# VectorE's order of work in the slots of the first attention: both lanes' reciprocals, then both lanes' row maxima, then the splits

**Trace summary.** One profiled execution on the slowest core, in us unless ns is written; L12 is line 12 of the kernel. 1 busy time (PEld: TensorE's weight loads), 2 busy tenths in 40 slices (PEclk: granted clock), 3 DMA queues, 4 the chain that ended last, 5 costly groups with the idle time before them and its releaser, 6 DMA issues.

```text
span 423.8 us, 9034 instructions; the slowest of 8 cores (420.7 to 423.8 us)
## 1 busy us (share of the span) xinstructions
PE 383.0 (90%) x2868; PEld 283.0 (67%) x2868; DVE 248.0 (59%) x985; ACT 267.1 (63%) x692; POOL 196.2 (46%) x315
## 2 busy tenths in 40 slices
PE   1599998999999999999899757999999999996996
PEld 1466665566656655666788735887787877864885
DVE  1866744543554445430358776877686776834684
ACT  1368987988888888884036432676575675662364
POOL 1623433433343434441000339999799798640000
PEclk9999999999999999999999996999999999998699
DMA  7710000000000000000000028203000000000001
GB/s 168 208 39 2 0 2 2 1 2 0 2 2 1 3 2 0 2 1 2 2 0 2 1 57 183 61 23 79 2 3 2 1 3 1 2 2 2 1 2 50
DMA packets 10990, 9.68 MB, mean 23 GB/s; under 512 B 2336, under 2 KB 8384, under 8 KB 10944
## 3 DMA queue, kind: packets, MB, share of 16 engines
q1 hardware_dynamic: 9600, 8.25, 8.0%
q10 hardware_dynamic: 1344, 0.85, 0.8%
HBM read 4.38 MB, written 0.52 MB: 12 GB/s over the span
## 4 chain that ended last, share of the span: by engine, by line
PE 72%; DVE 7%; ACT 7%; issue 6%; POOL 5%; DMA 2%; SPq 0%; DVEq 0%; POOLq 0%; ACTq 0%
PE R L1192 13%; PE O L1078 9%; PE R L1181 7%; PE R L1113 7%; PE O L1156 7%; PE R L1098 7%; ACT units L555 4%; PE O L970 3%; PE O L1143 3%; PE O L972 2%; PE O L971 2%; POOL units L419 2%; DMA tokens<-in 2%; PE O L1008 2%; PE R L970 2%
## 5 line engine op out<-in xcount | busy, mean ns | idle before, releaser
L419 POOL TENSOR_SCALAR units<-units,inverse_sum 128x128 f32<-128x128 f32 (+3 forms) x128 | 67.8, 535 | 107.7 <-DVE inverse_sum L816 107.7
L825 DVE CUSTOM_DVE_ANT_0 units<-R,causal 128x128 f32<-128x128 f32 (+3 forms) x128 | 61.3, 480 | 82.0 <-issue 71.2
L582 ACT ACTIVATE probs_t<-R 128x512 f32<-128x512 f32 x128 | 75.5, 600 | 51.9 <-PE R L1192 46.4
L879 DVE CUSTOM_DVE_ANT_0 units<-R,decay 128x512 f32<-128x512 f32 x128 | 85.6, 691 | 34.8 <-issue 29.7
L428 POOL TENSOR_SCALAR units<-units,max_b 128x512 f32<-128x512 f32 x128 | 87.7, 703 | 16.0 <-DVE max_b L879 15.7
L1192 PE MATMUL R<-ident,units 128*128 128x128 f32 x512 | 77.7, 275 | 1.8 <-DVE max_b L879 1.4
L555 ACT ACTIVATE units<-units,neg_max 128x128 f32<-128x128 f32 (+3 forms) x128 | 72.9, 570 | 5.0 <-DVE neg_max L825 5.0
L1192 PEld LDWEIGHTS R<-ident,units 128*128 128x128 f32 x512 | 63.2, 142 | 12.6 <-issue 4.4
L1181 PE MATMUL R<-k_pad,parts 128*128 128x512 f32 x128 | 62.2, 493 | 4.3 <-POOL k_pad L409 4.3
L547 ACT ACTIVATE probs_t<-R 128x128 f32<-128x128 f32 (+3 forms) x128 | 55.7, 440 | 4.3 <-PE R L1113 4.3
L1113 PE MATMUL R<-ident,units 128*128 128x128 f32 x320 | 53.8, 288 | 4.8 <-POOL units L419 2.7
(11 more groups left out here) (135 smaller groups left out, 557.9 us busy)
## 6 DMA issues: line engine op xcount, KB each, us to landing
parts<-heads_a SPq DMA_DIRECT2D x32, 128.0 KB, 2.4
heads_a<-in SPq DMA_DIRECT2D x2, 512.0 KB, 9.2
tokens<-in SPq DMA_DIRECT2D x2, 256.0 KB, 6.8
probs_t<-in ACTq DMA_DIRECT2D x2, 256.0 KB, 6.7
probs_t<-in SPq DMA_DIRECT2D x2, 256.0 KB, 9.4
wo_sb<-in SPq DMA_DIRECT2D x1, 512.0 KB, 10.6
out<-tokens SPq DMA_DIRECT2D x4, 128.0 KB, 1.9
decay<-in SPq DMA_DIRECT2D x1, 448.0 KB, 6.7
```

The source lines that it names most:

```text
L419: nc.gpsimd.tensor_scalar(probs_a[l][:, m % P_SLOTS[A], 0:cols], probs_a[l][:, m % P_SLOTS[A], 0:cols], inverse_sum[l][:, m:m + 1], 1.0, A ...
L582: nc.scalar.activation(probs_tb[l][:, t // 2 % PT_SLOTS_B, :, P * (i % 2):P * (i % 2) + P], turned_bank(l, B, t)[:, :].rearrange("p (j q) ...
L825: nc.vector.tensor_tensor_reduce(out=probs_a[l][:, n % P_SLOTS[A], 0:cols], in0=scores_bank(l, n)[:, 0:cols], in1=causal[:, SEQ - cols:SEQ ...
L879: nc.vector.tensor_tensor_reduce(out=logits_b[l][:, e % P_SLOTS[B], :], in0=scores_bank(l, e)[:, :], in1=decay[:, first:first + SEQ], scal ...
```

**Timings so far.**

| what | before |
|---|---|
| time, median of 3 runs (lowest to highest) | 426.25 us (425.09 to 426.47) |
| time of the profiled execution | 425.79 us |
| its span, slowest core | 423.8 us |
| spans of the 8 cores | 420.7 to 423.8 us |
| TensorE matmul busy | 383.0 us (90%) |
| VectorE busy | 248.0 us (59%) |
| ScalarE busy | 267.1 us (63%) |
| GpSimd busy | 196.2 us (46%) |
| row maxima of the first attention, VectorE | 128 of 480 ns on average |

**Reference program.**

```python
q = (x @ Wq).reshape(B, S, H, dk)          # H = 16 heads, dk = 64
k = (x @ Wk).reshape(B, S, H, dk)
v = (x @ Wv).reshape(B, S, H, dv)
scores = jnp.einsum('bqhd,bkhd->bhqk', q / math.sqrt(dk), k)
scores = scores + jnp.where(causal, 0.0, -jnp.inf).astype(scores.dtype)
attn = jax.nn.softmax(scores, axis=-1)
out = jnp.einsum('bhqk,bkhd->bqhd', attn, v).reshape(B, S, H * dv)
return x + out @ Wo
```

**Change tried.** VectorE's step of a slot is cut into four functions, and where both lanes are in the first attention, each function is done for both lanes before the next. VectorE's `run` now gets a `both_a`, as TensorE's does. In the slots in which only one lane is in this stage the order stays.

```diff
-            def step_a(l, n):
+            def prepare_a(l, n):
...
                 if (l, n) == (0, PREPARE_B_AT):
                     prepare_b()
+
+            def invert_sum(l, n):
                 m = n - 2
                 if 0 <= m < UNITS:
 
                     dve.wait_ge(exp_ready[l], m + 1)
                     nc.vector.reciprocal(inverse_sum[l][:, m:m + 1], row_sum[l][:, m:m + 1]).then_inc(inverse_ready[l], 1)
+
+            def mask_and_maximum(l, n):
                 if n < UNITS:
...
+
+            def part_a(l, n):
                 if n % TILES == 1 and n // TILES + 2 < HEADS_A:
                     split_part(l, n // TILES + 2)
+
+            def step_a(l, n):
+                prepare_a(l, n)
+                invert_sum(l, n)
+                mask_and_maximum(l, n)
+                part_a(l, n)
+
+            def both_a(n):
+                for l in LANES:
+                    prepare_a(l, n[l])
+                for l in LANES:
+                    invert_sum(l, n[l])
+                for l in LANES:
+                    mask_and_maximum(l, n[l])
+                for l in LANES:
+                    part_a(l, n[l])
...
-            run(head_a, step_a, tail_a, head_b, step_b, tail_b)
+            run(head_a, step_a, tail_a, head_b, step_b, tail_b, both_a)
```

**Estimate beforehand.** TensorE was taken to bound the first attention, working 38.43 of 40 us; 1.5 us of its waits for GpSimd's scaling could return, so 426.25 less 1.5 is 424.8 us, 8 times in 10 between 422.4 and 426.9.

**Effect.** The edit saved 0.9% of the run time.

| what | before | after |
|---|---|---|
| time, median | 426.33 us (4 runs) | 422.19 us |
| ratio of the times | | 0.991 (95%: 0.9886 to 0.9933) |
| span of the profiled execution, slowest core | 423.8 us | 420.3 us |
| scores of the first attention, start of the first to start of the last weight load | 24.6 to 192.8 us | 24.9 to 189.3 us |
| from the start of the output projection to the end of the span | 196.8 to 423.8 = 227.0 us | 193.4 to 420.3 = 226.9 us |

The kernel became 0.9% faster. All of the gain lies in the first attention: what follows it takes 227.0 us before and 226.9 after.

A forecast was written before the change was run, and what follows sets the result against it.

The forecast's parts named there:

- the slot that the forecast counted on: First attention, slot of 512 columns: TensorE idles 0.26 us before the transposes at 112.96; some 0.2 us comes back.
- such waits for GpSimd's scaling are few: 1.8 us in 7 places: First attention: TensorE's waits for the scaling, 1.8 us in 155 us, 2.0 us scaled to the stage; 1.5 us can return.
- the ceiling: First attention: TensorE's idle time, 1.57 us per 40 us, is the most that freeing TensorE earlier can return.
- in the other slots the scaling comes sooner but TensorE has work: First attention, other slots: scaling comes up to some us sooner, but TensorE gains nothing.
- What was forecast for the slot of 512 columns: Transposes start near 112.75 instead of 112.96, once scaling leaves the chain; some 0.2 of 0.26 us comes back.
- The risk that was named: Lane 0's maximum waits for lane 1's exponential and a reciprocal; 0.1 us in each of 68 slots, near 430 us.

**Why the prediction was too small.**

**The main cause, by measurement.** In one slot of four VectorE also splits a projected part; call it the split slot. Before, VectorE did lane 0's reciprocal, maximum (0.43 us) and split (0.69 us) there, and only then lane 1's reciprocal; GpSimd's scaling of 512 columns (0.70 us) waited for that reciprocal and TensorE's transposes for the scaling, 0.34 us each time, 11 times in full and once by half. With the new order in the split slots alone the kernel took 422.36 us, and with the new order in all other slots 425.97, where the kernel before took 425.99 beside them; the whole change made 422.19 us of 426.33. Either half of the change was enough: with only the reciprocals moved ahead it took 421.91 us, with only the splits moved back 422.71. Putting that one reciprocal behind one more maximum made 430.15 us of 425.37.

**Direction: held, with a cause that was only half named.** The forecast, 424.8 us in a range of 422.4 to 426.9, said that lane 1's reciprocal comes out from behind lane 0's row maximum and that the scaling then leaves TensorE's chain. That is the mechanism, but the gain lay in another slot, where the split made the reciprocal late. The time, 422.19 us, is 4.1 us under before where 1.5 were forecast, 0.2 us below the lower end of the range; the ratio, 0.991, is that of the lower end (422.4 to 426.25). That the direction came out is in part luck, for the slot that the forecast counted on gave some 0.4 us.

**The step that failed: "such waits for GpSimd's scaling are few: 1.8 us in 7 places".** The forecast took all that can return from this number. It came from the waits of TensorE's matmul rows, and the slot of the gain isn't in it. In that view the eight transposes of the split slot are one busy block of 1.43 us. A transpose is drawn with a modelled length of 0.27 us or more, while the weight loads of four take 0.42 us together, so the drawn tail of the fourth covers most of a 0.34 us stall: of the 0.38 us from 117.20 to 117.58 the matmul rows count 0.27 as busy. The waits of the weight-load rows in the same trace had it. From 30 to 185 us, before (engine, what waited, for what: us in total, times, longest):

```profile
PEld R L1113 <- POOL units L419: 8.5, 22, 0.5
```

and after:

```profile
PEld R L1135 <- POOL units L419: 2.0, 5, 0.6
```

That is 8.5 us in 22 places and not 1.8 in 7. It is no measure of the gain either: 6.5 us left this row and 4.1 us came back in the time. Place by place it reads well. Twelve of the 22 are the split slots, 4.0 us in all, close to the 4.1 us gained. Six are the slot of 512 columns with 0.49 us each, of which 0.41 stayed after the change under another name; the other four lie before 45 us.

The forecast also called the idle time of TensorE, 1.57 us in 40, the ceiling. Over about 175 us that is 6.9 us, and the gain stayed below it, but the gain did not come out of that idle time. From 60 to 180 us, before and then after (us; busy of PE, PEld, DVE, ACT, POOL with their instructions; granted clock; DMA share, GB/s):

```profile
60.00:180.00 120.00, 114.34 (x802) 73.63 (x801) 58.78 (x294) 102.33 (x314) 47.77 (x91) 1.00 0.01 1
60.00:180.00 120.00, 115.71 (x827) 75.94 (x826) 60.86 (x299) 104.55 (x322) 47.80 (x93) 1.00 0.01 1
```

The idle time of the matmul rows fell by 1.37 us, while 827 matmuls went through in place of 802: 3% more of them with 1.2% more busy time. The granted clock is 1.00 in both. The Trainium skill, in "Perfetto Trace Analysis", section "Identifying the Most-Contended Engine", says that the busy share of matmuls is no good measure of the headroom since they are pipelined, and points to the weight loads' busy share. The traces agree: from 60 to 180 us the weight loads were 73.63 us busy before and 75.94 after, 3% more like the count.

**The second step that failed: the sequence behind one slot was not followed into the split slot.** The forecast took its 0.2 us from the slot of 512 columns and said that in the other slots the scaling comes sooner but TensorE has work. For the split slot the trace before gave the sum: the maximum starts at 115.52, the split follows at 115.87 and ends at 116.56, lane 1's reciprocal starts at 116.47, and the chain of waits had the scaling from 116.83 to 117.53 as a link, with only four transposes beside it. The forecast had used the maximum's row only as evidence of slack.

**What was forecast for the slot of 512 columns was too much.** Of the 0.26 us there, 0.2 was to come back; 0.06 did, for TensorE then waits for lane 1's maximum, whose end is followed by another 0.16 us before the transposes start (111.26 to 111.42). The forecast let them start right at the new end of that maximum. There are six such slots, so 0.06 each is some 0.4 us. With all slots but the split slots in the new order the kernel was at 0.9995 of before (0.9977 to 1.0014), while 1.5 us less would be 0.9965: what the forecast rested on was not there, and what was there it hadn't priced.

**The risk that was named did not come.** The forecast feared that lane 0's maximum, now behind lane 1's exponential and reciprocal, would push TensorE by 0.1 us in each of 68 slots. It put that near 430 us; 6.8 us more than 426.25 is 433. Lane 0's maximum does wait behind lane 1's reciprocal, and that one for ScalarE: 0.52 us of idle VectorE at 112.42 in the trace after. The next scores come 1.4 us later (the maximum starts at 113.95), so it delays nothing, as the 2.09 us of idle VectorE ahead of that maximum before the change had suggested. The later split of lane 0 cost nothing either: with the splits left where they were and only the reciprocals first the time was 421.91 us, against 422.19 with the whole change.

**What to carry to other kernels.**

When TensorE is nearly always busy, take its stalls from the weight-load rows and from the chain of waits, not from the idle time of the matmul rows: a stall that is hardly longer than one drawn matmul mostly doesn't show there. Take them place by place, for the total of the weight-load rows was larger than what came back in time (6.5 us against 4.1). When an engine's queue serves two lanes, ask of each short instruction that another engine waits for (here a reciprocal of 0.15 us) how much unrelated work of the other lane stands ahead of it, and do it for every kind of slot: the costly one is the slot with the extra operation. Such a reordering pays until the consumer no longer waits and no more: moving the reciprocals alone (421.91 us) was worth as much here as the whole change (422.19).

**What the runs showed of the hardware.**

The runs show nothing new of the chip, but one thing of how small gains show. In the part before 52 us the same removed stall brought nothing once, since TensorE then waited 0.50 us in place of 0.21 for ScalarE's copy of the values; later in the stage it brought 0.31 us a repeat or more, but for the one repeat in which the stall had been half as long. In the repeat from 106.66 to 116.81 us the two effects added up to within 0.01 us: 0.32 for the new order in the split slot alone and 0.08 for the new order in the other slots alone, 0.41 with both.
